# Moving a router's layer norm and logits from a loop of their own into the pass that makes their input

## The edit

The loop over tokens leaves `phase_route` for the case that this input takes; what stays of it there is a branch for longer edge lists. In the joint pass the result of tile t-2 is normed and stored as `xn2`, turned, multiplied with the router's weights, and its logits are kept in a small buffer; `ln_b` is added to the tile, which is stored as `xs`, so `x2` isn't stored in this case and the experts no longer make `xs`. The projection is made of three single-pass products of high and low parts in place of a full float32 product. To make room, the query features have a buffer of four heads in place of twelve and run two groups ahead in place of a whole tile, one copy of several buffers goes, the ring holds 32 gathers in place of 36, and the projection's weights lend their room once they are split. All copies of the turned features are on ACT. The biases `b2` and `bproj` are added to the table rows in `phase_g`, and not by GpSimd in the pass. In `phase_route` the weights' low parts are split between GpSimd and DVE, and `phase_combine` has nine preloaded tiles in place of six.

```diff
-REST = 6
+REST = 9
...
     # phase_g, VectorE, for each tile's table row
+                dve.wait_ge(dot_done, t * 2 + 2)
+                dve.tensor_tensor(row[b][:, 0:D], row[b][:, 0:D], last_b[:, :], ALU.add).then_inc(rowb_done, 1)
...
     # mix_out
-    RING = 36
+    RING = 32
...
-        qp, qpt = s.sb("qp", [P, HEADS * M]), s.sb2("qpt", [P, 4 * P])
+        qp, qpt = s.sb("qp", [P, 4 * M]), s.sb2("qpt", [P, 4 * P])
...
+        def later(t, g):
+            return divmod(6 * t + g + 2, 6)
...
                 def load_own(h):
+                    if h == 1:
+                        sp.wait_ge(wl_done, KC)
                     if h >= 2:
                         sp.wait_ge(acc_done, 2 * (h - 1))
+                    if h >= 3:
+                        sp.wait_ge(part_full, h - 2)
...
                 def store(t):
                     if merged:
-                        sp.wait_ge(out_done, t + 1)
+                        sp.wait_ge(xn_done, t + 1)
+                        sp.dma_start(dram["xn2"][t * P:(t + 1) * P, :], xn).then_inc(xn_out, 16)
+                        sp.wait_ge(xs_done, t + 1)
...
                 # GpSimd
-                    pool.tensor_tensor(x[t % XR][:, :], x[t % XR][:, :], bias[:, :], ALU.add).then_inc(xb_done, 1)
+                    for t in range(NT):
                         gathers(t)
+                        if t >= 2:
+                            layernorm_rstd(pool, mv, vps, rstd, keep["ln_eps"], keep["minus_half"], mean_done, vps_done, rstd_done, t - 2)
...
                 # ScalarE
                 def exps(t, g):
                     act.wait_ge(nb_done, 6 * t + g + 1)
-                    if t:
-                        act.wait_ge(turn_full, 6 * (t - 1) + g + 1)
+                    if t or g >= 2:
+                        act.wait_ge(turn_full, 6 * t + g - 1)
...
-                    act.activation(qpt[0][:, :], turn[:, :], ACT.Identity, bias=eps[:, 0:1]).then_inc(qpa_done, 1)
+                    act.activation(qpt[g % 2][:, :], turn[:, :], ACT.Identity, bias=eps[:, 0:1]).then_inc(qpt_done, 1)
...
                 # VectorE
-                    dve.tensor_scalar(qpt[1][:, :], turn[:, :], MIX_EPS, None, ALU.add).then_inc(qpd_done, 1)
...
+                def moments(u):
+                    for i in range(2):
+                        dve.bn_stats(st[:, i, :], x[u % XR][:, i * (D // 2):(i + 1) * (D // 2)]).then_inc(st_done, 1)
...
+                def normed(u):
+                    dve.wait_ge(rstd_done, u + 1)
+                    if u:
+                        dve.wait_ge(xn_out, 16 * u)
+                        dve.wait_ge(xn_turned, 2 * u)
+                    dve.tensor_scalar(xn, x[u % XR][:, :], mv[:, 0:1], rstd[:, 0:1], ALU.subtract, ALU.mult).then_inc(xn_done, 1)
...
+                def shifted(u):
+                    dve.wait_ge(xn_done, u + 1)
+                    dve.tensor_tensor(x[u % XR][:, :], x[u % XR][:, :], shift[:, :], ALU.add).then_inc(xs_done, 1)
...
                 # TensorE
-                    for k in range(KC):
-                        mm = pe.matmul(pj[:, 0:384], at[:, k, :], w[:, k, 384 * c:384 * c + 384], start=(k == 0), stop=(k == KC - 1))
-                    mm.then_inc(proj_full, 1)
+                    ks, o = range(KC), slice(384 * c, 384 * c + 384)
+                    product3(pe, pj[:, 0:384], [at_h[:, k, :] for k in ks], [at_l[:, k, :] for k in ks],
+                             [w_h[:, k, o] for k in ks], [w_l[:, k, o] for k in ks]).then_inc(proj_full, 1)
...
+                def norm_turns(u):
+                    pe.wait_ge(xn_done, u + 1)
+                    pe.wait_ge(acc_done, 2 * min(u + 2, NT))
+                    for i in range(2):
+                        for j in range(3):
+                            k = 3 * i + j
+                            mm = pe.transpose(out_b[i][:, j * P:(j + 1) * P], xn[:, k * P:(k + 1) * P], keep["ident"][:, :])
+                        mm.then_inc(xn_turned, 1)
+                def route_parts(u):
+                    if u == 0:
+                        pe.wait_ge(wr_in, 32)
+                    else:
+                        pe.wait_ge(log_done, u)
+                    pe.wait_ge(xt_done, 2 * u + 2)
+                    pe.wait_ge(res_done, 2 * min(u + 2, NT))
+                    for k in range(KC):
+                        q = k % 4
+                        mm = pe.matmul(pj[32 * q:32 * q + 32, 0:P], wr[:, k, :], own[(u + 1) % 2][:, k * P:(k + 1) * P], start=(k < 4),
+                                       stop=(k + 4 >= KC), tile_position=(0, 32 * q), skip_group_check=True)
+                    mm.then_inc(part_full, 1)
...
-                for t in range(NT + 1):
+                for t in range(NT + 3 if merged else NT + 1):
                     for g in range(6):
...
-                        if t + 1 < NT and g % 2 == 0:
-                            dashes(t + 1, g)
+                        td, gd = later(t, g)
+                        if td < NT and g % 2 == 0:
+                            dashes(td, gd)
...
+                        if merged and t >= 3 and g == 0:
+                            route_parts(t - 3)
+                        if merged and t >= 3 and g == 1:
+                            route_logits(t - 3)
+                        if merged and 2 <= t < NT + 2 and g == 5:
+                            norm_turns(t - 2)
...
     # phase_route: transfers (the loop over tokens is now under general(sp))
+            sp.dma_start(moe["b1"][:, :], io["eb1"].partition_broadcast(P)).then_inc(c_in, 16)
+            for n in range(S):
+                load_down(n)
             for k in range(KC):
                 sp.dma_start(moe["w1"][:, k, :], io["eW1"][k * P:(k + 1) * P, :]).then_inc(w_in, 16)
+            for n in range(S, len(JOBS)):
+                load_down(n)
...
     # phase_route, GpSimd: ten of the 16 low parts; VectorE makes the others behind its last spots_of
+            for n in range(LOWS):
+                e, c = JOBS[n]
+                pool.wait_ge(hi_done, n + 1)
+                o = w2_h[:, c, e * D:(e + 1) * D]
+                pool.tensor_tensor(w2_l[:, c, e * D:(e + 1) * D], stage[n % S][:, :], o.bitcast(F32), ALU.subtract).then_inc(lo_done, 1)
             pool.wait_ge(row_done, 1)
...
     # phase_route, ScalarE
+            for n in range(S):
+                down_high(n)
             act.wait_ge(gap_done, 1)
             act.activation(second[:, :], second[:, :], ACT.Exp).then_inc(exp_done, 1)
+            for n in range(S, len(JOBS)):
+                down_high(n)
             for i in range(2):
                 act.wait_ge(same_done, i + 1)
                 act.activation(cols[:, i, :, WT:2 * WT], cols[:, i, :, 0:WT], ACT.Copy, scale=ids[:, 0:1]).then_inc(parts_done, 1)
```

More of the change, by code:

```diff
@@ L2085, in mix_out @@
             e, e_in = held.e, held.e_in
-            rows = s.sb("rows", [P, RING, TROW2])
-            ald, own = s.sb2("ald", [P, P]), s.sb2("own", [P, TROW2])
+            OWN = RING - GR
+            rows = s.sb("rows", [P, OWN, TROW2])
+            extra = lent[:, 0:GR * TROW2].rearrange("p (r n) -> p r n", n=TROW2)
+            ald, own = [s.sb("ald0", [P, P])], s.sb2("own", [P, TROW2])
             rel = s.sb2("rel", [P, SLOTS, GR])
@@ L2109, in mine, with row, source_logits @@
             return longest <= CAP if merged else longest > CAP
+        def later(t, g):
+            return divmod(6 * t + g + 2, 6)
+        def row(r):
+            return rows[:, r, :] if r < OWN else extra[:, r - OWN, :]
+        def source_logits(r, n):
+            where = rows[:, r:r + n, D + 1:D + 2] if r < OWN else extra[:, :, D + 1:D + 2]
+            return where.rearrange("p (c k) a -> p c k a", k=GR)
         def place(h, c):
@@ L2187, in gathers @@
                             pool.sem_inc(gather_go, 1)
+                        if h == 1 and place(h, c) == OWN:
+                            pool.wait_ge(wl_done, KC)
                         for k in range(GR):
@@ L2190, in gathers @@
                             if h < 2:
-                                pool.indirect_dma_start(rows[:, place(h, c) + k, :], None, tab, at).then_inc(rows_in[h % 2], 16)
+                                pool.indirect_dma_start(row(place(h, c) + k), None, tab, at).then_inc(rows_in[h % 2], 16)
                             else:
-                                pool.indirect_dma_start(rows[:, place(h, c) + k, :], None, tab, at,
+                                pool.indirect_dma_start(row(place(h, c) + k), None, tab, at,
                                                         bounds_check=bound, oob_is_err=False).then_inc(rows_in[h % 2], 16)
                 if merged:
[L2197 to L2204, removed]
-                    pool.tensor_tensor(x[t % XR][:, :], x[t % XR][:, :], bias[:, :], ALU.add).then_inc(xb_done, 1)
-                    if merged and t >= 1:
-                        gathers(t)
+                    for t in range(NT):
+                        gathers(t)
```

(154 more changed lines are left out.)

394 lines of the change are left out of this document (195 added, 199 removed).

## The program it belongs to

```python
xn = layernorm(x)
x = x + gat(xn, edges) + linear_attention(xn)          # gat: W1, 4 heads of 512, elu, W2, 1 head of 768; + b2
                                                       # linear_attention ends in out @ w_proj.T + b_proj
h = layernorm(x)
logits = h @ Wr + br                                   # 768 x 8
top_vals, top_idx = top_k(softmax(logits), 2)          # weights: top_vals / sum
out = sum over the two experts e of weight * (gelu(h @ W1[e] + b1[e]) @ W2[e] + b2[e])
x = x + (layernorm(out) * ln_g + ln_b)
```

## Baseline

| | |
|---|---|
| median of 3 runs | 3534.08 us (3533.99 to 3537.86) |
| profiled execution | 3530.35 us, span 3528.7 us |
| busy, share of the span | PE 87%, DVE 54%, ACT 32%, POOL 44% |

### Profiler output for the unedited kernel

One profiled execution on the slowest core, in us unless ns is written; L12 is line 12 of the kernel. 1 busy time (PEld: TensorE's weight loads), 2 busy tenths in 40 slices (PEclk: granted clock), 3 DMA queues, 4 the chain that ended last, 5 costly groups with the idle time before them and its releaser, 6 DMA issues. The chain is left out here.

```text
span 3528.7 us, 62778 instructions
## 1 busy us (share of the span) xinstructions
PE 3074.5 (87%) x21762; PEld 2515.1 (71%) x21763; DVE 1911.5 (54%) x4456; ACT 1131.4 (32%) x2421; POOL 1537.3 (44%) x1512
## 2 busy tenths in 40 slices
PE   7985999999999699999799996799999996689930
PEld 6974777777777488899799996566666663489930
DVE  4854666666666454444422222566666664633357
ACT  2323444444344243333412212233333322323321
POOL 1335777777777200000000002777777771333346
PEclk9997999999999799999899997899999997589975
DMA  5746888888888464544565664888888874657777
GB/s 185 233 162 227 269 266 275 270 272 267 274 270 269 130 188 130 141 131 138 170 123 85 88 90 130 290 288 289 290 286 291 288 228 132 222 188 240 242 242 268
DMA packets 276408, 755.62 MB, mean 214 GB/s; under 512 B 86635, under 2 KB 99646, under 8 KB 272902
## 3 DMA queue, kind: packets, MB, share of 16 engines
q1 hardware_dynamic: 178886, 366.15, 35.3%
q0 software_dynamic: 97216, 385.59, 34.1%
HBM read 676.48 MB, written 167.42 MB: 239 GB/s over the span
## 5 line engine op out<-in xcount | busy, mean ns | idle before, releaser
L939 POOL DMA_INDIRECT k_rows<-tab,k_pick x576 | 583.9, 1014 | 227.6 <-issue 162.9
L2193 POOL DMA_INDIRECT m_rows<-tab,a_e x460 | 477.9, 1039 | 148.7 <-issue 137.5
L1394 PE MATMUL k_num<-k_rows,k_wt 128*32 128x384 f32 (+1 forms) x3200 | 283.1, 494 | 15.1 <-ACT k_wt L1034 15.1
L144 PE MATMUL g_prod<-g_w_hi,g_h_h 128*128 128x384 f32 x768 | 258.6, 337 | 10.1 <-DVE g_h_l L1804 10.1
L145 PE MATMUL g_prod<-g_w_lo,g_h_h 128*128 128x384 f32 x768 | 258.2, 336 | 0.0
L146 PE MATMUL g_prod<-g_w_hi,g_h_l 128*128 128x384 f32 x768 | 258.1, 336 | 0.0
L1656 PE MATMUL f_prod<-f_a_h,f_w_hi 128*128 128x512 f32 (+1 forms) x672 | 253.6, 377 | 2.2 <-DVE f_w_lo L1599 2.2
L1658 PE MATMUL f_prod<-f_a_h,f_w_lo 128*128 128x512 f32 (+1 forms) x672 | 246.4, 367 | 0.0
L1657 PE MATMUL f_prod<-f_a_l,f_w_hi 128*128 128x512 f32 (+1 forms) x672 | 246.3, 366 | 0.0
L1768 POOL MEMSET g_row<- 128x1 f32 x2 | 0.1, 100 | 542.3 <-issue 542.3
L2518 PE MATMUL m_pj<-a_w,m_at 128*128 128x384 f32 x600 | 208.4, 498 | 7.8 <-DVE m_x L2303 7.8
(11 more groups left out here) (377 smaller groups left out, 7648.8 us busy)
## 6 DMA issues: line engine op xcount, KB each, us to landing
agg<-k_outb SPq DMA_DIRECT2D x100, 384.0 KB
f_a_in<-agg SPq DMA_DIRECT2D x100, 384.0 KB, 7.4
g_h<-h SPq DMA_DIRECT2D x25, 1024.0 KB, 11.9
ys<-e_y SPq DMA_DIRECT2D x56, 384.0 KB, 3.3
h<-f_e SPq DMA_DIRECT2D x16, 1024.0 KB, 5.2
tab<-q_xn SPq DMA_DIRECT2D x25, 388.5 KB, 5.5
tab<-g_row SPq DMA_DIRECT2D x25, 385.5 KB, 4.6
m_own<-tab SPq DMA_DIRECT2D x25, 385.5 KB, 7.7
```

The costliest lines, as they stand in the source:

```text
L144: pe.matmul(out, x_hi[k], w_hi[k], start=(k == 0), stop=False)
L939: pool.indirect_dma_start(rows[:, place(u, n), :], None, dram["tab1"], at, bounds_check=bound, oob_is_err=False).then_inc(rows_in[i], 16)
L1394: mm = pe.matmul(num[i][o, 0:n], wt[u % 2][:, v, o], rows[:, place(u, 2 * (half + v) + g), a:a + n], start=(v == 0), stop=(v == 1), tile_p ...
L2193: pool.indirect_dma_start(rows[:, place(h, c) + k, :], None, tab, at, bounds_check=bound, oob_is_err=False).then_inc(rows_in[h % 2], 16)
```

## Measured

The kernel now needs 1.3% more time.

The changed kernel takes 3584.0 us (median of 4 runs, 3569.81 to 3591.72) against 3535.8 us before: a ratio of 1.0132, with a 95% interval of 1.0098 to 1.0165. It is slower by 1.3%, clear of the noise, and outside the forecast range. The profiled execution has a span of 3579.0 us.

What follows compares the result with a forecast made beforehand. The prediction took TensorE to pace the joint pass, and transfers and the layer norm's chain to bound the routing loop. Waiting 18, tail 6, routing -80 and combine -4 gave -60 us: 3474 us, range 3435 to 3512 us.

Steps and rivals of the forecast that it cites:

- the 60 us that were forecast: Whole kernel: the sum of the prediction's terms, 18 + 6 - 80 - 4 = -60 us.
- the estimate of 0.7 us more waiting a tile: Joint pass: TensorE waits 0.7 us more per tile, 18 us in all.
- three reasons for waiting: Joint pass: lookahead of two head groups, own rows after an earlier tile's partial logits, ring releasing rows later; together 0.7 us.
- The strongest case named for the other side: Joint pass: own rows and gathers 4 us late every tile, TensorE waits 100 us, time 3555 us; slower had 0.08.
- 8% for any slowing: Whole kernel: chance 0.08 of slower, against 0.89 for faster and 0.03 for the same.
- The work per tile was forecast as unchanged: Joint pass, TensorE: projection 1.7 us less a tile, routing work moved in costs about as much.
- the forecast 0.178 us: Joint pass: time of each single 128x384 projection matmul, taken from the table stage; 36 cost about 6.4 us a tile.
- 80 us less 6 us for the longer tail of the pass: Behind the pass: minus 80 us from the removed loop after costs coming back; the longer tail adds 6 us.
- The 100 us of token loop: Routing behind the pass: the loop over tokens goes, saving 100 us.
- About 20 us were to come back: Routing: expert weights, 9.4 MB, no longer load under the loop, and the list waits behind their splits; about 20 us.
- 4 us from three fewer reloads: Combine: three fewer reloads, 1.2 MB at 311 GB/s, save 4 us.

## Review

### Why the prediction was wrong

**The main cause.** The change made the ring of gathered rows smaller, 32 places in place of 36, and this closed a loop through three engines that sets the pace of the joint pass. With 32 places the last eight of a tile's 20 gathers, and not the last four, wait until TensorE has summed the first rows of the tile before. Then follow eight issues at 1.31 us (10.2 us), 5.7 us of landing, 4 us on VectorE for the edge maxima and 14.3 us of TensorE's work up to the release of the next places, 34.2 us in all. GpSimd waits for TensorE, VectorE for the rows and TensorE for VectorE, so no engine is full: TensorE's busy share fell from 94% to 86%. The pass became 105 us longer over 24 tiles. Giving the changed kernel its 36 places back, with everything else of the change kept (and a stand-in of equal work for the low part of the projection's weights), took it from 3577.9 to 3479.15 us, 1.3% or 46 us faster than the kernel before. So with 36 places, and with that stand-in, the change saves most of the 60 us that were forecast. Making the ring smaller in the kernel before, and nothing else, made that 58 us slower.

**The step that failed** is the estimate of 0.7 us more waiting a tile. The prediction listed the ring among three reasons for waiting and put one small number on all of them. TensorE's wait for the edge maxima went from 0.68 us to 4 us, and a tile from 29.17 to 33.56 us: 4.4 us more and not 0.7. The strongest case named for the other side, own rows and gathers 4 us too late in every tile, is close to what happened to the gathers: it gave the waits 100 us, and the pass became 105 us longer. It still came to 3555 us only, mainly because less was saved behind the pass and about 11 us were lost ahead of it; 8% for any slowing was too little. The loop could have been seen beforehand: the gathers that wait for a sum can be counted from the ring's size, at 1.31 us each, and followed to the point where TensorE needs the maxima. Its length is harder to get: a sum of this kind, with lengths from the changed kernel, gave 34 to 36 us a tile for the kernel before with the small ring, where 31.85 us were measured.

**What the count of TensorE's work missed.** The work per tile was forecast as unchanged, because a cheaper projection would pay for the routing work moved in. That held: with 36 places all the routing work and the three-part projection came at 0.4 us a tile, and each projection product took 0.173 us at the full clock against the forecast 0.178 us. But TensorE's clock was taken as given. After a wait of 4 us the granted clock of the pass is 0.91 on average, and the first projection half runs at the lower of its two levels (0.52 granted from 2594.5 to 2600.4 us), 0.32 us a product, which adds about 2.6 us to its 18 products. That lengthens the same loop. Products that nobody reads, put into the wait, held the clock at 1.00 and gave back 20 to 25 us. The Trainium skill (TensorE: Matmul & The Clock Gate, "HAM oscillation — how this bites in real kernels") describes this pattern: a wait in each pass of a loop lowers the clock and its cost is paid anew in every pass. The trace agrees, with 0.32 against 0.173 us a product.

**Behind the pass** the saving was 64 us, where the sum had 80 us less 6 us for the longer tail of the pass. The 100 us of token loop went, as forecast, and the tail became 7 us longer (from the last transpose of edge maxima to the last result: 31.0 us before, 38.1 us after). About 20 us were to come back, for the weights alone; 28.6 us did. The first 10.0 us are constants, whose transfers start only when the ranking's stage does; VectorE waits 23.7 us there, but 13.7 us of this is the change of stage, which took 13.2 us in the kernel before too. The other 18.6 us are a longer ranking, 54.3 us in place of 35.7 us, and GpSimd's part in splitting the weights accounts for nearly all of it. Seven two-input steps of VectorE, slow while GpSimd split, brought the row numbers 9.7 us later: one of 200 columns took 1.86 us and not 0.37 us, and the one-input reduction behind it kept its 0.36 us. GpSimd then had 5.3 us of splitting left before it could start its share of the ranking, and this share, with which the ranking ended, took 20.5 us in place of 16.7 us. The Trainium skill (SBUF — State Buffer, Who interferes with whom) says that a VectorE instruction with two inputs from SBUF contends with a GpSimd instruction that reads SBUF, and one with a single input does not. The two durations agree with it. These steps were read from the trace and not tried apart.

**Combine** was to gain 4 us from three fewer reloads. All that follows the first expert gather, experts and combine, became 1.7 us shorter in the profiles; combine was not measured by itself.

**What stays open.** In the kernel before, a ring of 32 costs 2.7 us a tile; in the changed one, going back to 36 saves 3.9 us. The fallen clock (about 0.9 us a tile, from the run in which products that nobody reads filled TensorE's wait) and the order of the loads (about 0.5 us, from the run that issued edge lists and residual rows earlier, a gain that is not clear of the noise) are together of the size of the difference, but both lie in the same loop and were not taken away together. With the small ring alone the clock fell too, in four of 13 tiles. Why rows land 5.5 us after the last issue in the changed kernel and 3.6 us in the kernel before with the small ring is only partly explained: with those loads out of the way it was still 4.9 us. Of the 11.6 us that had been lost before the pass began, 5.6 us fall in stages that the change leaves alone; in the other profiles of this study the end of these stages lay anywhere from 1710.4 to 1716.0 us (1716.3 us here), so this is no more than the spread between executions. The rest was not looked into.

### What to carry to other kernels

Before giving up places of a ring buffer for room, count which transfers will then wait for which consumer, and add up the whole loop from the release of a place to the next use (issue times the number held back, landing, the work in between). If that sum is over the present period, the loop sets the new one, however idle the engines look. Where TensorE's clock falls in a wait, the wait should be priced together with the slower products behind it.

### What the runs showed of the hardware

- 24 products that nobody reads, 3.11 us a tile on TensorE, made the kernel 20 to 25 us faster: the granted clock stayed at 1.00 and did not fall to a mean of 0.91.
- In the kernel before with the small ring TensorE waited 1.90 to 2.73 us ahead of nine projection halves that still took 4.04 us each, and 2.45 to 3.88 us ahead of four that took 5.7 to 6.9 us. In the changed kernel waits of 3.92 and 4.21 us were followed by products at 0.32 us in place of 0.173 us. The length of the wait alone thus does not tell which way it goes (2.73 us without a slow half, 2.45 us with one).
- A small two-input VectorE step took up to five times as long (1.86 against 0.37 us) beside GpSimd's subtraction, and a one-input step was not slowed (0.36 us). Seven such two-input steps account for 9.7 us.
